# Lead scores with queries in partitions on 64-row tiles, and combination weights spread by DMA and applied by GpSimd

## The diff under test

Lead scores have queries and heads in partitions instead of keys: a unit is 16 queries of 8 heads in each of two PSUM banks, 512 keys long. It is made of two matmuls on 64-row tiles (content) and four on 64x64 tiles (relative positions), and one VectorE reduction over both banks gives 128 x 2 maxima, with no copy and no transpose for each group. 32 units a batch take the place of 16 groups of four tiles. The operands are made by GpSimd in four parts each, ahead of all units. The weights of the experts stay in f32, go to DRAM once a batch, and come back spread over partitions by DMAs that GpSimd issues; GpSimd multiplies them in (`weigh_block`), two slots behind the gate. Query and key rows are reordered for this (heads in two halves of eight in place of even and odd), in the weights' layouts and in the DMAs that build the stacks.

```diff
-NLEAD = 2
-TURN_BANK, TAIL_BANK = 2, 3
+NPAIR = 2
+QL = 16
+NL = S // QL
+TAIL_BANK, OUT_BANK = 6, 4
 UNIT = 8
 NU = KB * NG // UNIT
 QU = QG * UNIT
-NGATED = 2
-NCOPY = 2
+NGATED = 3
+NINNER = 3
+NSPREAD = 3
...
+            def store_combine(b):
+                sp.wait_ge(combine_t_done, b + 1)
+                sp.nop(nofuse=True)
+                sp.dma_start(combine_dram, combine_t).then_inc(combine_stored, 16)
...
-            def group_operands(b, g):
-
-                if g == 0:
-                    pool.wait_ge(lead_in, 16 * (b + 1))
+            def content_operands(b):
+                pool.wait_ge(scores_a, ONE + NL * b)
+                for part in range(N_OPS):
+                    js = slice(part * S // HD // N_OPS, (part + 1) * S // HD // N_OPS)
+                    pool.tensor_tensor(content_op[:, js],
+                                       q_pc[:, 0, :].rearrange("p (j i) -> p j i", i=HD)[:, js].unsqueeze(2).broadcast_to(
+                                           [P, S // HD // N_OPS, HP, HD]),
+                                       ownb[:].unsqueeze(1).unsqueeze(3).broadcast_to([P, S // HD // N_OPS, HP, HD]),
+                                       ALU.mult).then_inc(content_ready, 1)
+
+            def rel_operands(b):
+                pool.wait_ge(lead_in, 16 * (b + 1))
+                for part in range(N_OPS):
+                    js = slice(part * S // HD // N_OPS, (part + 1) * S // HD // N_OPS)
+                    pool.tensor_tensor(rel_op[:, js],
+                                       lead[:, :, js].rearrange("p a j -> p j a").unsqueeze(3).broadcast_to(
+                                           [P, S // HD // N_OPS, HP, HD]),
+                                       ownb[:].unsqueeze(1).unsqueeze(1).broadcast_to([P, S // HD // N_OPS, HP, HD]),
+                                       ALU.mult).then_inc(rel_ready, 1)
+
+            def load_spread(f, n):
+
+                if n == 0:
+                    pool.wait_ge(combine_stored, ONE + 16 * (f + 1))
                     pool.nop(nofuse=True)
-
-                pool.wait_ge(scores_a, ONE + KB * NG * b + KB * max(g - 1, 0))
-                pool.tensor_tensor(content_op[:, g % 2, :].rearrange("p (h q) -> p h q", q=QG),
-                                   q_pc[:, 0, QG * g:QG * (g + 1)].unsqueeze(1).broadcast_to([P, H, QG]),
-                                   ownb[:].unsqueeze(2).broadcast_to([P, H, QG]), ALU.mult).then_inc(operands_a, 1)
-                for u in range(2):
-                    last = pool.tensor_tensor(rel_op[:, g % 2, 256 * u:256 * (u + 1)].rearrange("p (h i) -> p h i", i=H),
-                                              lead[:, :, 2 * g + u:2 * g + u + 1].broadcast_to([P, H, H]),
-                                              ownb[:].unsqueeze(1).broadcast_to([P, H, H]), ALU.mult)
-                last.then_inc(operands_a, 1)
+                    pool.wait_ge(inner_done, ONE + BLK * f)
+                    pool.nop(nofuse=True)
+                elif n >= NSPREAD:
+                    pool.wait_ge(inner_done, ONE + BLK * f + n - NSPREAD + 1)
+                    pool.nop(nofuse=True)
+                pool.dma_start(spread[:, n % NSPREAD, :].unsqueeze(1),
+                               combine_dram[2 * n:2 * n + 2].unsqueeze(1).broadcast_to([2, I, S])
+                               ).then_inc(spread_in[n % NSPREAD], 16)
+
+            def weigh_block(f, n):
+                uses = len(range(n % NSPREAD, BLK, NSPREAD))
+                pool.wait_ge(spread_in[n % NSPREAD], 16 * (uses * f + n // NSPREAD + 1))
+                pool.nop(nofuse=True)
+                if n >= NINNER:
+                    pool.wait_ge(down_mm, (BLK + 1) * f + n - NINNER + 1)
+                    pool.nop(nofuse=True)
+                pool.wait_ge(gated_done, (BLK + 1) * f + n + 1)
+                pool.tensor_tensor(inner[:, n % NINNER, :], gated[:, n % NGATED, :], spread[:, n % NSPREAD, :],
+                                   ALU.mult).then_inc(inner_done, 1)
+                if n < BLK - NSPREAD:
+                    load_spread(f, n + NSPREAD)
...
+            def one_batch(b, feed):
+                first_norm(b + 1)
+                query_copies(b + 1)
+                content_operands(b + 1)
+                rel_operands(b + 1)
+                if feed:
+                    for n in range(NSPREAD):
+                        load_spread(b - 1, n)
+                for k in range(SLOTS):
+                    if k == SECOND_NORM:
+                        second_norm(b)
+                    if feed and 2 <= k < BLK + 2:
+                        weigh_block(b - 1, k - 2)
...
-            def copy_scores(b, g, tiles):
-                if g >= NCOPY and 0 in tiles:
-                    act.wait_ge(key_maxima, NG * b + g - NCOPY + 1)
-                for kb in tiles:
-                    act.wait_ge(scores_a, ONE + KB * NG * b + KB * g + kb + 1)
-                    act.copy(copied[:, g % NCOPY, kb, :], bank[(KB * g + kb) % NLEAD]).then_inc(scores_copied, 1)
...
+                    if n == UNIT:
+                        act.nop(nofuse=True)
+                        act.wait_ge(combine_stored, ONE + 16 * b)
...
-            def group_halves(b, g):
-
-                half = copied[:, g % NCOPY]
-                dve.wait_ge(scores_copied, KB * NG * b + KB * (g + 1))
-                dve.tensor_tensor(half[:, 0:2, :], half[:, 0:2, :], half[:, 2:4, :], ALU.max).then_inc(half_maxima, 1)
-                if g >= NCOPY:
-                    dve.wait_ge(max_turned, NG * b + g - NCOPY + 1)
-                dve.wait_ge(half_maxima, NG * b + g + 1)
-                dve.tensor_tensor(key_max[:, g % NCOPY, :], half[:, 0, :], half[:, 1, :], ALU.max).then_inc(key_maxima, 1)
-
-            def group_reduce(b, g):
-                if g == 0:
+            def lead_maxima(b, u):
+                if u == 0:
                     dve.wait_ge(col_max_turned, ONE + b)
-                dve.wait_ge(max_turned, NG * b + g + 1)
-                dve.tensor_reduce(col_max[:, :, g], bank[TURN_BANK].bitcast(BF16)[:, 0:KB * P].rearrange(
-                    "p (c k) -> p c k", k=P), AX_X, ALU.max).then_inc(group_maxima, 1)
+                dve.wait_ge(scores_a, ONE + NL * b + u + 1)
+                pair = 2 * (u % NPAIR)
+                dve.tensor_reduce(col_max[:, :, u], ps[:, pair:pair + 2, :], AX_X, ALU.max).then_inc(group_maxima, 1)
 
             def negate_maxima(b):
-                dve.wait_ge(max_stored, ONE + 64 * b)
+                dve.wait_ge(max_stored, ONE + 32 * b)
                 dve.wait_ge(col_max_turned, ONE + b + 1)
-                dve.tensor_scalar(max_rows[:], bank[TURN_BANK].bitcast(BF16)[0:KB * NG, 0:P], -1.0, None,
-                                  ALU.mult).then_inc(max_rows_done, 1)
+                dve.tensor_scalar(max_rows[:].rearrange("r (a c i) -> r c a i", a=HP, c=2),
+                                  bank[0].bitcast(BF16)[0:2 * NL, 0:P].rearrange("r (c a i) -> r c a i", a=HP, c=2),
+                                  -1.0, None, ALU.mult).then_inc(max_rows_done, 1)
 
             def gate_block(f, n):
                 e = (BLK + 1) * f + n
                 dve.wait_ge(silu_done, e + 1)
                 dve.wait_ge(up_mm, e + 1)
+                if n >= NGATED:
+                    dve.wait_ge(inner_done, ONE + BLK * f + n - NGATED + 1)
                 dve.tensor_tensor(gated[:, n % NGATED, :], bank[5], silu_g[:, n % 2, :],
                                   ALU.mult).then_inc(gated_done, 1)
-
-            def weigh_block(f, n):
-                if n >= 2:
-                    dve.wait_ge(down_mm, (BLK + 1) * f + n - 1)
-                dve.wait_ge(gated_done, (BLK + 1) * f + n + 1)
-                dve.wait_ge(spread_mm, BLK * f + n + 1)
-                dve.tensor_tensor(inner[:, n % 2, :], bank[6], gated[:, n % NGATED, :],
-                                  ALU.mult).then_inc(inner_done, 1)
...
-                    link(dve.tensor_scalar(combine[:], combine[:], 2.5, None, ALU.mult))
-                    link(dve.tensor_copy(combine_pc[:, :, 0, :], combine[:]))
-                    link(dve.tensor_tensor(combine_rest[:], combine[:], combine_pc[:, :, 0, :], ALU.subtract))
-                    link(dve.tensor_copy(combine_pc[:, :, 1, :], combine_rest[:]))
-                    dve.tensor_tensor(combine_pc[:, :, 2, :], combine_rest[:], combine_pc[:, :, 1, :],
-                                      ALU.subtract).then_inc(combine_done, 1)
...
-                    if maxima_next and 1 <= k <= NG:
-                        group_halves(b + 1, k - 1)
+                    if maxima_next and k < len(LEADS):
+                        for u in range(LEAD_AT[k], LEAD_AT[k + 1]):
+                            lead_maxima(b + 1, u)
+                    if maxima_next and k == TURN_AT:
+                        negate_maxima(b + 1)
                     steps(3 * k + 1)
-                    if maxima_next and LAG <= k < NG + LAG:
```

(166 more changed lines are left out.)

127 lines of the change are left out of this document (54 added, 73 removed).

## The computation

```python
mod = silu(c) @ wmod                        # sa, ca, ga, sb, cb, gb of each batch
h = layernorm(x) * (1 + ca) + sa
q, k, v = proj(Wq), proj(Wk), proj(Wv)      # 16 heads of 8
scores = (q @ k.T + einsum('bhqd,qkd->bhqk', q, rel_emb[clip(q_pos - k_pos)])) / sqrt(8)
local = softmax(scores) @ v
sigma = elu(q) + 1
combined = gate * local + (1 - gate) * (sigma @ M) / (sigma @ z + 1e-6)
x = x + ga * (combined @ Wo.T + bo)
h = layernorm(x) * (1 + cb) + sb
s = sigmoid(h @ gate_w.T)                   # 32 experts in 8 groups
# 4 groups by the sum of their two best (s + bias), then 8 experts of them
combine = 2.5 * s_chosen / sum(s_chosen)    # 0 for experts not chosen
routed = einsum('tei,ehi->th', silu(h @ w_gate) * (h @ w_up) * combine, w_down)
x = x + gb * (routed + shared_expert(h))
```

## Baseline

| | |
|---|---|
| time, median of 3 (lowest to highest) | 1384.65 us (1384.35 to 1384.84) |
| the profiled execution, time and span | 1377.94 us, 1376.1 us |
| busy over the span: PE, DVE, ACT, POOL | 1138.9, 724.4, 756.0, 372.0 us |
| one loop pass (300 to 460 us) | 160 us, about 98 of them the second stage (307 to 405 us) |
| L501, ACT copies of lead scores, x512 | 283.7 us |
| L745, L749, L755, DVE on lead scores, in one second stage | 11.7, 7.8, 11.2 us |
| L768, L776, DVE product and weighing, in one second stage | 11.6, 11.1 us |
| L877, L878, L879, L876, DVE splitting of the weights, in one second stage | 1.0, 0.5, 0.6, 0.2 us |
| first wait of L1045 in the attention stage, for the max rows' DMA | 4.0 us |
| mean granted TensorE clock | 0.967 |

### One profiled run, no edit

How to read it: one execution, slowest core, us unless ns; L and a number is a source line. 1 busy time by engine, 2 the same in 40 slices (tenths; PEclk the granted TensorE clock), 3 DMA queues, 4 the chain that set the end, 5 groups by cost and what they waited for, 6 DMA issues and landing times. The chain is left out here.

```text
span 1376.1 us, 37217 instructions
## 1 busy us (share of the span) xinstructions
PE 1138.9 (83%) x14673; PEld 739.7 (54%) x14724; DVE 724.4 (53%) x1575; ACT 756.0 (55%) x1301; POOL 372.0 (27%) x428
## 2 busy tenths in 40 slices
PE   2556966898779989798798988799897987988898
PEld 1325733675457645575456754576455754566455
DVE  7784278226852377335862268523773358601654
ACT  1574665666447655465546664476554655465322
POOL 5681155014412144012420144111440124200000
PEclk9997998899999999999999999999999999999999
DMA  4520241025002230023200250022300242000000
GB/s 162 121 60 10 68 90 33 12 67 102 22 19 68 42 79 4 20 68 69 55 1 21 67 96 27 19 68 38 76 12 20 68 71 54 1 11 11 0 8 8
DMA packets 73627, 63.62 MB, mean 46 GB/s; under 512 B 23793, under 2 KB 71921, under 8 KB 72305
## 3 DMA queue, kind: packets, MB, share of 16 engines
q1 hardware_dynamic: 73456, 61.17, 18.8%
HBM read 42.14 MB, written 19.01 MB: 44 GB/s over the span
## 5 line engine op out<-in xcount | busy, mean ns | idle before, releaser
L501 ACT CAST copied<-ps 128x512 bf16<-128x512 f32 x512 | 283.7, 589 | 208.5 <-PE ps L1018 103.5
L511 ACT ACTIVATE probs<-ps 128x512 f32<-128x512 f32 x512 | 294.1, 598 | 171.4 <-PE ps L1052 142.4
L427 POOL TENSOR_TENSOR content_op<-q_pc,ownb 128x512 bf16<-128x512 bf16 x128 | 140.6, 1098 | 484.2 <-PE ps L1014 262.9
L1052 PE MATMUL ps<-qrel,rel 128*128 128x32 bf16 x5120 | 210.7, 194 | 0.0
L1052 PEld LDWEIGHTS ps<-qrel,rel 128*128 128x128 bf16 x5120 | 182.4, 103 | 0.0
L1045 PE MATMUL ps<-qst,kst 128*128 128x64 bf16 x2560 | 138.2, 200 | 49.5 <-DMA qst<-max_rows_by_slot 30.6
L431 POOL TENSOR_TENSOR rel_op<-lead,ownb 128x256 bf16<-128x256 bf16 x256 | 178.1, 716 | 0.0
L1045 PEld LDWEIGHTS ps<-qst,kst 128*128 128x128 bf16 x2560 | 104.4, 102 | 110.1 <-issue 70.4
L1068 PE MATMUL ps<-probs,v_ones 128*32 128x256 f32 x2048 | 158.6, 390 | 2.7 <-ACT probs L511 1.7
L755 DVE TENSOR_REDUCE col_max<-ps 128x4 bf16<-128x512 bf16 x128 | 89.2, 697 | 101.7 <-PE ps L966 101.7
L1131 PE MATMUL ps<-probs,wd 128*128 128x512 f32 x272 | 140.8, 598 | 1.7 <-DVE probs L768 1.7
(11 more groups left out here) (172 smaller groups left out, 1577.6 us busy)
## 6 DMA issues: line engine op xcount, KB each, us to landing
qst<-q_pieces SPq DMA_DIRECT2D x96, 64.0 KB
qrel<-q_pieces SPq DMA_DIRECT2D x16, 384.0 KB
qrel<-q_pieces SPq DMA_DIRECT2D x16, 256.0 KB
q_pieces<-q_pc SPq DMA_DIRECT2D x8, 384.0 KB, 4.4
k_pieces<-k_pc SPq DMA_DIRECT2D x8, 384.0 KB, 4.9
q_pieces<-q_even SPq DMA_DIRECT2D x8, 384.0 KB, 3.6
q_pieces<-q_odd SPq DMA_DIRECT2D x8, 384.0 KB, 4.4
k_pieces<-far_pc SPq DMA_DIRECT2D x8, 384.0 KB, 5.5
```

The lines of the kernel that those rows point to most:

```text
L427: pool.tensor_tensor(content_op[:, g % 2, :].rearrange("p (h q) -> p h q", q=QG), q_pc[:, 0, QG * g:QG * (g + 1)].unsqueeze(1).broadcast_t ...
L501: act.copy(copied[:, g % NCOPY, kb, :], bank[(KB * g + kb) % NLEAD]).then_inc(scores_copied, 1)
L511: act.activation(probs[:, u % 2, :, q0:q0 + QG], bank[n % NT].rearrange("p (h q) -> p h q", q=QG), ACT.Exp, scale=SCORE_SCALE).then_inc(ex ...
L1052: last = pe.matmul(by_query[:, :, j:j + 2], rel[:, t0:t0 + P], qrel[:, :, q0:q0 + 2], start=False, stop=(j == QG - 2), skip_group_check=True)
```

## A guess before measuring

TensorE was taken to bound the stage's steady part, with VectorE's in-order chain holding it at 350 to 360 us; 10 us a stage, 60 in six, plus some 5 for max rows gave 1318 us, 8 in 10 between 1260 and 1392.

## Measured

The kernel now needs 3.6% more time.

The kernel with the change took 1432.2 us (median of 4, 1427.82 to 1435.91) beside 1384.5 us for the kernel before: 1.0358 times as long, 95% interval 1.031 to 1.0405. It is slower, and outside the forecast range. The profiled execution took 1427.82 us, its span is 1426.0 us.

What follows compares the result with a forecast made beforehand.

Steps and rivals of the forecast that it cites:

- 16 weighings of about 1.2 us and DMA issues, with two slots of slack: GpSimd, per stage after an attention pass: its forecast work, weighing the experts' outputs and issuing loads, with room left over.
- milder way to slower: Spreading DMAs arrive late behind the stack loads and stall VectorE through the gated buffers, near 1400 us; slower in all 0.21.
- the gain of 50 forecast for them: Stages after attention passes, feed-forward between lead scores: forecast 10 us shorter each, 60 us in six.
- its terms, 60 and 5 us: Whole kernel: 60 us from six shorter stages, some 5 us from max rows arriving before attention starts.
- 0.42 us if the tiles run side by side: TensorE's lead scores: each of 32 new units takes 0.42 us if 64-row tiles overlap, 13.5 us a stage.
- three changes of tiling: TensorE's lead scores: each unit changes tiling three times, an estimated 0.11 us a change, 10.5 us a stage.
- The fear of six separate matmuls (1480 us): Strongest rival: row tiles don't overlap, units cost six times 0.21 us plus switches, stage grows 15 to 20; slower overall 0.21.
- VectorE's reduction: VectorE, per stage: 32 reductions of 1,024 elements at about 1.23 us add 39 us, against 44 us removed.
- TensorE some 4 us a stage shorter: TensorE, per stage: old lead scores (22 us) and some 6 us of transposes and spreading matmuls go, new units come.
- the stalls around it: Stage after attention: the gain is mostly a shorter hand-over chain and fewer stalls, as both limiting engines shorten only slightly.
- the max rows: Start of attention: max rows arrive before attention starts, which saves some 5 us.

## Looking back

### Why the prediction was wrong

**Main cause.** The loads that spread the experts' weights over the partitions are too slow for three tiles in flight. Each has a source whose outermost dimension is 2 (two experts), and runs on about two of the 16 DMA engines: 15.3 us of engine time a load (8.6% of 16 engines' span, over 128 loads) and 8.2 us to landing, 23 to 28 us for three that were issued while the next batch's operand stacks were being loaded. With the same bytes, queue and tiles, but an outermost dimension of 16 (each row stored eight times), the kernel took 1322.96 us instead of 1432.2 us, and GpSimd's waiting for loads fell from 209.9 to 3.0 us. With three loads a batch in place of sixteen it took 1326.94 us. So the slow loads cost some 109 us, and all else in the change gains some 58 us on the 1380.62 us of the kernel before in that comparison. In the profiled executions with the two kinds of load the five full passes of the loop (lead scores and a feed-forward in each second stage) differ by 66.2 us, the pass after them by 10.2 and the last two feed-forwards by 29.5. On GpSimd's queue the wider loads also have larger packets (10240 in place of 67584), but their engine time is nearly the same, 13.4 us; and with ScalarE issuing the loads on its hardware queue, where packets are 2 KB either way, the same edit took the kernel from 1729.97 to 1332.43 us. There the engine time of a load rose from 11.0 to 14.1 us while the kernel became 398 us faster: the bytes don't move more cheaply from sixteen stored rows than from two, more of them move at once. The new lead scores without the weighing on GpSimd weren't tried.

The Trainium skill, page "DMA: Bandwidth & Descriptors", section "Why a DMA increments its semaphore by 16 and not by 1", says that the number of engines is the largest up to 16 that divides the slowest dimension of both sides. By that rule the loads get two engines, then sixteen. The runs agree on the two: on ScalarE's queue 11.0 us of engine time a load, one every 5.27 us, are 2.1 engines at work; the number with sixteen rows is in no record. The page also says that on a hardware queue each engine used posts its own increment of the semaphore; these runs agree, with 130 packets a load for 128 rows on ScalarE's queue, then 144. And it says that a hardware queue always takes the lowest-numbered engines and GpSimd's queue goes round; the loads on ScalarE's queue, 5.27 us apart where GpSimd's came every 3.34 us, fit that, though no record here names the engines, and ScalarE's queue was itself held at times (two issues in one second stage took 12.43 and 14.39 us).

**The step that failed.** The prediction gave GpSimd "16 weighings of about 1.2 us and DMA issues, with two slots of slack" and no term for the load's own time; late loads were only a milder way to slower, at 1400 us, and tied to the loads of the stacks. The weighing was sized rightly (1.27 us). Missing was the loop of a tile: weighing 1.27, gap to the issue of the next load 0.54, landing 8.2 us, over three tiles 3.34 us a block, against the 2.49 us a block of the kernel before where a feed-forward runs alone. So the last two feed-forwards, for which the prediction had no term, lost 28.2 us, and the five full passes 24.3 us, which with the gain of 50 forecast for them is over 70. The "slack" of GpSimd was also an average: where the feed-forward runs alone, its weighing, gap and issue (1.27 + 0.54 + 0.83) are 2.64 us a block even when every load is there in time, more than 2.49.

**The clock fell as well.** While TensorE waited for the down projection's input (4.72 us busy in 350 to 360 us), the granted clock fell to 0.66 in the next 20 us; a 512-column f32 product of the gate took 0.63 us there and 0.39 to 0.40 at full clock. The kernel with 16-row loads is at 1.00 in those two windows (360 to 380 us) and busy 10 of 10 us. The lower clock came after the waiting; how much of the loss it makes was not separated.

**The rest of the sum held.** With the loads out of the way the kernel took 1323 to 1327 us, where the prediction said 1318 (its terms, 60 and 5 us off 1384.65, give 1320):

- TensorE's lead scores. Forecast was, for a unit of 16 queries (two matmuls on 64-row tiles, four on 64x64 tiles), 0.42 us if the tiles run side by side, and 0.33 us for three changes of tiling. The timeline of the kernel with 16-row loads (start us, duration us):

```profile
368.57 0.50 PE L1135 MATMUL ps<-h_hi,wg_lo 128*128 128x512 f32 x1
368.91 0.40 PE L1136 MATMUL ps<-h_lo,wg_hi 128*128 128x512 f32 x1
369.14 0.39 PE L1137 MATMUL ps<-h_hi,wg_hi 128*128 128x512 f32 x1
369.47 0.39 PE L1050 MATMUL ps<-k_pc,content_op 64*128 64x512 bf16 x2
369.79 0.41 PE L1059 MATMUL ps<-rel_lead,rel_op 64*64 64x512 bf16 x4
370.13 0.50 PE L1135 MATMUL ps<-h_hi,wu_lo 128*128 128x512 f32 x1
370.47 0.39 PE L1136 MATMUL ps<-h_lo,wu_hi 128*128 128x512 f32 x1
370.70 0.39 PE L1137 MATMUL ps<-h_hi,wu_hi 128*128 128x512 f32 x1
370.94 1.02 PE L1158 MATMUL ps<-probs,wd 128*128 128x512 f32 x2
...
372.55 0.50 PE L1135 MATMUL ps<-h_hi,wg_lo 128*128 128x512 f32 x1
```

  The two content matmuls together take 0.39 us and the four of relative positions 0.41, no longer than the 0.39 us of a single one of 512 columns before: the tiles do run side by side. A unit lies between the start at 369.14 of the product before it and the next at 370.13, 0.99 us; with 0.23 us for that product, 0.76 us are the unit's, where 0.75 had been forecast. The fear of six separate matmuls (1480 us) had no ground.
- VectorE's reduction took 1.228 us, as forecast (1.23), 38.7 us a stage.
- A slot lasts 3.98 us (368.57 to 372.55), as long as before (370.30 to 374.24, 3.94 us). So in these two slots the steady part gained nothing, where the sum had TensorE some 4 us a stage shorter; the gain is in the stalls around it, where the prediction put most of it. Starts of second stages are 152.1 us apart where they were 160.5: 8 us a pass where 10 were forecast. Attention's first score comes 89.7 us after the second stage began (308.03 to 397.71), where it was 97.4 (308.38 to 405.83). The 4.0 us that it waited for the max rows before have become 3.2 us in which the profile shows no wait, with the rows' loads issued 9 us ahead of that score where it was 3. Over the first six attention stages these idle times add up to 20.8 us where they were 26.8, near the 5 us forecast for the max rows.
- One stretch has no term in the prediction: up to the first second stage the kernel after needs 181.2 us where the one before needed 175.4, and so (180.8 to 183.9) do all kernels with the change. Its cause was not looked for.

**The milder risk** that the prediction named, near 1400 us, was half right: late loads were the trouble, but neither where nor how it had them. They were late without the stack loads too (3.34 us a block in the last feed-forward), and the wait did not come through the gated buffers to VectorE, whose product waited for a weighing once in the whole span:

```profile
  POOL probs L479: 2.8, 1
```

It came through the down projection, the next product on TensorE that needs the weighing's result. TensorE stood idle 78.5 us before it, waiting for weighings; with 16-row loads it stood idle 0.0 us there.

### What to carry to other kernels

Give a new DMA in a loop a term of its own: (use + gap + landing) / tiles in flight, against the pace of the fastest stage that it feeds, not the average one. Give the engine that issues it a second one: use + gap + issue. Look at the outermost dimension of both of its access patterns, and compare the engine time of a load with the spacing of loads that queue behind each other: 11.0 us against 5.27 says that two engines work. Engine time over landing is only a hint, since landing holds waiting too: it was 1.9 with two rows, and with sixteen only 2.4 in the median and 4.6 for the fastest. On a hardware queue the packets beyond the rows gave 2 and 16 (130 and 144 for 128 rows). A broadcast from a few rows can be widened by storing the rows several times.

### What the runs showed of the hardware

- The same 2-row loads came more slowly on a hardware queue, with three in flight on either: one every 5.27 us on ScalarE's in 2 KB packets, one every 3.34 us on GpSimd's software queue in 500-byte packets (kernels of 1729.97 and 1432.2 us).
- With 16 rows a load needed 13.4 us of engine time (8.1% of 1321.9 us times 16, over 128) and landed in 2.9 us at best, 5.5 in the median; in bf16 (half the bytes) with 2 rows it needed 8.5 us (5.1% of 1326.1 us times 16, over 128) and landed in 5.3 in the median.
- GpSimd's issue of a load took 0.83 us with 2 rows and 0.54 us with 16.
